# Summing the states of past steps ahead of a step's first jobs on TensorE, in a Mamba block followed by a mixture of experts

## The diff under test

In each step the first half's jobs move behind the sums of the even state of the step before, and, in the first step of a group, also behind the sums of its odd state. Nothing else is changed: the same instructions are done, with the same waits, and the second half's jobs stay last.

```diff
                     if odd and k % GROUP_STEPS != 1:
                         sum_states(*odd, 1, first)
-                    for kind, i, d in jobs_at(k, 0, past, last):
-                        fill(b, kind, i, d)
                     if even:
                         sum_states(*even, 0, first)
                     if even and k % GROUP_STEPS == 0:
                         sum_states(*even, 1, first)
+                    for kind, i, d in jobs_at(k, 0, past, last):
+                        fill(b, kind, i, d)
                     for kind, i, d in jobs_at(k, 1, past, last):
                         fill(b, kind, i, d)
                 rebase()
```

## What the kernel has to compute

```python
# x: (8, 512, 512) float32
xn = _rmsnorm(x, w_norm)
xs, res = jnp.split(xn @ W_in, 2, axis=-1)          # 2 x 1024 channels
xs = _silu(_depthwise_causal_conv(xs, conv_w, conv_b))   # 4 taps
xdbc = xs @ W_xp                                     # 128 + 16 + 16
delta = softplus(dt_r @ W_dt + b_dt)
# for each of 512 times t, 1024 channels d, 16 states n:
#   h = h * exp(delta * A) + delta * B * u ;  y = sum_n h * C
y = _selective_scan(xs, delta, A, B, C, D)           # + u * D
out = (y * _silu(res)) @ W_out + x
x = _layernorm(x + out)
# then 8 experts (hidden 352), top 2, and a shared expert:
x = _layernorm(x + _L0_ffn_ref(x, ...))
```

## The kernel as it stood

| | before |
|---|---|
| median of 3 runs | 2963.81 us (2962.18 to 2964.71) |
| the profiled execution's own time | 2964.35 us |
| its span in the profile | 2962.6 us |
| mean granted TensorE clock | 0.912 |
| TensorE busy (PE) | 2414.7 us, 82% |
| VectorE busy (DVE) | 2024.2 us, 68% |
| GpSimd busy (POOL) | 1990.3 us, 67% |
| ScalarE busy (ACT) | 1720.3 us, 58% |
| busy in 1050 to 1590 us, two sequences: PE / DVE / ACT / POOL | 460.91 / 469.28 / 407.27 / 478.61 us of 540 |

### Its profile

One profiled execution on the slowest core, in us unless ns is written; L12 is line 12 of the kernel. 1 busy time (PEld: TensorE's weight loads), 2 busy tenths in 40 slices (PEclk: granted clock), 3 DMA queues, 4 the chain that ended last, 5 costly groups with the idle time before them and its releaser, 6 DMA issues. The chain is left out here.

```text
span 2962.6 us, 31042 instructions
## 1 busy us (share of the span) xinstructions
PE 2414.7 (82%) x9769; PEld 1454.1 (49%) x9769; DVE 2024.2 (68%) x2349; ACT 1720.3 (58%) x2702; POOL 1990.3 (67%) x750
## 2 busy tenths in 40 slices
PE   7668778987887898788789778877867999999940
PEld 2344554554454455445445544544545566665520
DVE  2688988988888898888889888898852111111137
ACT  4767787787778678677867777777410121112112
POOL 0988997988889789888978888899601111111136
PEclk9789889998999999899899989988869999999975
DMA  3545554556455544555554554455346222211148
GB/s 121 161 150 161 179 175 152 164 168 191 145 173 174 169 158 163 184 158 171 167 176 154 168 177 167 156 160 184 113 162 239 65 67 68 64 64 65 64 135 298
DMA packets 188606, 446.48 MB, mean 151 GB/s; under 512 B 21784, under 2 KB 21912, under 8 KB 187160
## 3 DMA queue, kind: packets, MB, share of 16 engines
q1 hardware_dynamic: 158208, 373.70, 38.9%
q0 software_dynamic: 10800, 35.40, 3.9%
q10 hardware_dynamic: 19440, 35.40, 3.1%
HBM read 400.00 MB, written 44.42 MB: 150 GB/s over the span
## 5 line engine op out<-in xcount | busy, mean ns | idle before, releaser
L965 DVE TENSOR_TENSOR_SCAN v<-ps,v 128x512 f32<-128x512 f32 x1024 | 1200.1, 1206 | 118.6 <-ACT ps L663 99.8
L463 POOL TENSOR_TENSOR v<-du,b_bc 128x2048 f32<-128x2048 f32 x256 | 1160.9, 4539 | 149.8 <-PE ps L850 129.6
L663 ACT ACTIVATE ps<-delta,a_neg 128x512 f32<-128x512 f32 x1024 | 691.0, 690 | 295.5 <-DVE v L965 294.5
L803 PE MATMUL ps<-xn_t,w_in 128*128 128x512 f32 x1024 | 533.7, 671 | 151.2 <-DVE u L925 95.6
L850 PE MATMUL ps<-ident,v 128*128 128x128 f32 x4096 | 555.9, 285 | 85.0 <-POOL v L471 83.0
L850 PEld LDWEIGHTS ps<-ident,v 128*128 128x128 f32 x4096 | 499.2, 148 | 236.4 <-issue 136.8
L1213 POOL DMA_INDIRECT xg<-x_dram,got x71 | 67.5, 951 | 567.1 <-PE moe_ps L1293 476.4
L973 DVE TENSOR_TENSOR v<-v,ps 128x1024 f32<-128x1024 f32 x352 | 420.9, 1196 | 40.2 <-ACT ps L671 40.1
L471 POOL TENSOR_TENSOR v<-v,c_bc 128x1024 f32<-128x1024 f32 x160 | 377.7, 2361 | 59.9 <-DVE v L965 59.7
L803 PEld LDWEIGHTS ps<-xn_t,w_in 128*128 128x128 f32 x1024 | 211.2, 217 | 402.6 <-issue 241.0
L1302 PE MATMUL moe_ps<-w,xt 128*128 (+1 forms) x1200 | 373.9, 465 | 1.8 <-ACT xt L1391 1.5
(11 more groups left out here) (176 smaller groups left out, 2489.7 us busy)
## 6 DMA issues: line engine op xcount, KB each, us to landing
b_bc<-bc_rows_dram SPq DMA_DIRECT2D x256, 512.0 KB, 4.5
c_bc<-bc_rows_dram SPq DMA_DIRECT2D x512, 256.0 KB, 3.9
w_in<-w_in_dram SPq DMA_DIRECT2D x128, 256.0 KB, 2.9
y_rows_dram<-y ACTq DMA_DIRECT2D x71, 256.0 KB, 2.0
w<-w_dram SPq DMA_DIRECT2D x9, 1408.0 KB, 12.7
w_f<-w_f_dram SPq DMA_DIRECT2D x42, 256.0 KB, 6.3
x_in<-x_dram SPq DMA_DIRECT2D x8, 1024.0 KB, 7.6
acc<-x_dram SPq DMA_DIRECT2D x8, 1024.0 KB, 8.0
```

The source lines that it names most:

```text
L463: pool.tensor_tensor(v[:, k % RING_V], du[:, GW * g:GW * (g + 1)].unsqueeze(2).to_broadcast(each), b_bc[:, k % RING_BC].unsqueeze(1).to_br ...
L663: act.activation(da_ps[s % RING_DA][:], delta[:, blk], ACT.Exp, scale=a_neg[:, blk, state:state + 1]).then_inc(da_made, 1)
L803: last = pe.matmul(bank[:], w_in[:, n % W_RING, c], xn_t[:, c, :], start=c == 0, stop=c == KC - 1)
L965: dve.tensor_tensor_scan(h, da_ps[s % RING_DA][:], h, 0.0, ALU.mult, ALU.add).then_inc(scanned, 1)
```

## Forecast, written ahead of the run

VectorE, closely followed by GpSimd, was taken to carry the first 2,250 us. Six sequences gaining 2 to 2.5 us each, 12 to 15 us less small losses, gave 2950 us, range 2932 to 2969 us.

## On the chip

New time over old: 1.005, so close to no change.

| | before | after |
|---|---|---|
| median of 5 runs | 2962.9 us (2959.83 to 2964.71) | 2977.2 us (2975.16 to 2980.68) |
| ratio | | 1.005, 95% interval 1.0035 to 1.0065 |
| the profiled execution's own time | 2964.35 us | 2975.38 us |
| span / mean granted TensorE clock | 2962.6 us / 0.912 | 2973.6 us / 0.914 |
| busy PE / DVE / ACT / POOL, us | 2414.7 / 2024.2 / 1720.3 / 1990.3 | 2417.8 / 2027.4 / 1717.5 / 1990.5 |

A forecast was written before the change was run, and what follows sets the result against it.

The forecast's parts named there:

- the refill of GpSimd's ring in step 1: Step 1 of six sequences: skip and even sums move into the gap before the turn; GpSimd's refill about 3 us earlier.
- a fall of 20: Whole kernel: GpSimd's total wait for TensorE's sums, 129.6 us before, should fall by about 20 us.
- That 2 to 2.5 us of these 3 survive VectorE's stalls: Six sequences: of 3 us gained at step 1's refill, 2 to 2.5 stay; 6 times that is 12 to 15 us.
- That the `res` job of step 9 is quicker: Step 9: two sums fill the 3.76 us bank wait before the 6.70 us `res`; TensorE may leave at better clock.
- The small losses where a job is one sum late: `res` or `out` jobs now one sum late; taken off the 12 to 15 us gain, without a size of their own.
- The way to the other side: First-half jobs late by 0.9 to 1.9 us delay decays and scans 1.5 us in eight sequences: 2976 us; slower 0.15.

## Afterwards

### Why the prediction was wrong

The kernel took 2977.2 us against 2962.9, ratio 1.005 (1.0035 to 1.0065); forecast was 2950 us, a gain.

**The main cause of what was measured.** Jobs of the shared expert whose takers, ScalarE and VectorE, have no time to spare for them now come later, in six of eight sequences. (A job is a piece of work of TensorE beside the sums; its taker is the engine that empties its bank.) Two places carry most of the loss.

The first is the end of a sequence. Taking the new order back in step 30 alone, of a sequence's 32, gave 2969.8 us (ratio 1.0022, 1.0013 to 1.0031, against 1.005, 1.0035 to 1.0065, for the whole change), so by the medians about half of the 14.3 us came back. Before, a sum lay between the last `v` job and the first `down` job of the shared expert, inside a wait for VectorE. With the sum done earlier TensorE stands still there for 2.48 us instead of 1.61. In three of six sequences of the profiled execution its granted clock over the job then falls from 1.00 to 0.67, that is to 1.2 GHz for some two thirds of it, and the job takes 4.8 to 4.95 us instead of 3.25; before, this happened in none. The Trainium skill says in TensorE: Matmul & The Clock Gate, section What's actually happening, that "the default state is throttled, and activity releases the throttle"; the trace agrees in that the clock fell only behind the longer pause, though not behind each. The longer job alone is not what costs: with the new order in step 30 only, the job was long in five of six sequences and the kernel took 2964.0 us against 2962.6, not resolved. It costs because the next `down` job then also stands behind a sum. ScalarE waits 2.46 us for it, its decays come late, and VectorE loses 0.8 to 1.0 us in each sequence in which the clock fell; where it did not fall, VectorE gained 0.5 to 0.8 us, so that in this one execution the turns of sequences cost only 0.7 us net, where they gained 4.0 us with step 30 taken back. With the new order in steps 28 to 31 and 0 alone, where the clock fell in five of six, the kernel took 2969.3 us (ratio 1.0023, 1.0014 to 1.0032).

The second place is the `v` job of step 27. VectorE now waits 0.85 us for it and loses 0.97 us in each of six sequences, 5.8 us, the largest single part of the 11 us between the two profiled executions. With the new order in that step alone it was 0.5 us a sequence, and 2964.0 us in all (ratio 1.0009, 1.0 to 1.0018); the other 0.47 us comes from the new order in step 26, whose turns end that much later in the trace.

**The rest of the loss.** Steps 1 to 12 alone made 2966.5 us (1.0013, 1.0003 to 1.0022), steps 13 to 26 alone 2965.2 us (1.0005, not resolved). How much of these small parts is their own and how much comes from one another is open.

**That the refill of GpSimd's ring in step 1 comes about 3 us earlier: right.** GpSimd's wait at the refill fell from 3.85 to 1.01 us in the sequence shown, and its waits for the sums from 129.6 to 112.6 us in all (a fall of 20 was forecast).

**That 2 to 2.5 us of these 3 survive VectorE's stalls, in each of six sequences: the step that failed.** No net gain reached the time: with the new order in steps 1 to 12 alone the kernel was 3.8 us slower, not 12 to 15 faster. The earlier refill survived to the next refill only, which waited 5.33 us for its rows of B instead of 2.54; in total that wait grew from 19.8 to 39.8 us. The load of those rows stands on its queue behind a load of C rows, which waits for ScalarE to have copied the row before. But the queue is not the whole reason. With the load of B rows put first, the new order in steps 1 to 12 still gave no gain (2951.2 against 2947.8 us, a difference within the noise). VectorE then waited 6.3 us less for GpSimd (11.7 to 5.4 us) and 13.0 us more for ScalarE (252.2 to 265.2 us). In the kernel before, VectorE's waits for GpSimd are 18.6 us in the whole stage, and between steps 1 and 9 of the sequence shown there is none, so an earlier refill there had hardly anyone to help. The prediction took GpSimd's wait as VectorE's time. How much of the gain was never there, and how much a late `res` job in these steps took back, is open.

**That the `res` job of step 9 is quicker: right, and partly eaten, as was also said.** It took 3.70 instead of 6.70 us in the sequence shown, VectorE caught up by 3.0 us, and then waited 3.15 us for GpSimd instead of 1.44. What was not seen is the price in the step before: there a `res` job stands behind an odd sum that VectorE has yet to weigh. With the B rows first TensorE waited 3.75 us for it, and ScalarE 3.48 us for the job.

**The small losses where a job is one sum late: mis-sized.** They were taken off as a remainder and are the result, 14.3 us. The prediction looked for them in `res` and `out` jobs; the two places above are `v` and `down` jobs. The way to the other side that was named, jobs late by 0.9 to 1.9 us that delay ScalarE's decays and so VectorE's scans by 1.5 us in each of eight sequences, for 2976 us, had 15 in 100. It comes close in kind, and that its time nearly meets the measured 2977.2 us is in part luck: six sequences lost and not eight, VectorE waited for the `v` job itself, and the lower clock has no place in the way that was named. The trace of before held the warning: VectorE waited for `v` jobs already (7.5 us in 7 waits), and the `v` job of step 27 ended 0.14 us before VectorE came for it, so that any delay beyond that had to show.

### What to carry to other kernels

When work on an engine that keeps its program's order is reordered, look at each piece for the time between its end and the moment when its taker arrives. Pieces with microseconds of slack can move, pieces with none can't. The total of one engine's waits is no gain to be had: here 17 us less waiting for the sums brought nothing, while 19.8 us less waiting for B rows came with 14.7 us. Ask who waits for that engine next, and what else the change moves. A piece of work that fills a pause is worth keeping there even if it could run earlier: taken away, the pause grows and the next job may start at the lower clock.

### What the runs showed of the hardware that was not expected

- Of two pauses of TensorE at the same place, 1.61 or 1.62 us left it at full clock in six of six sequences, in each of seven kernels. Pauses of 2.29 to 2.48 us brought it down for the next job in some sequences only: three of six in one kernel, five of six in two others. The job took 3.25 us or 4.8 to 4.95 us.
- At another place the granted clock over a `res` job was 0.55 behind a pause of 3.76 us (the job took 6.70 us) and 1.00 behind one of 1.26 us (3.70 us). A sum held up at a group's start can cost the job behind it its clock as well: the `res` job of step 8 ran at 0.63 and took 5.68 us where TensorE had waited 3.75 us for that sum, and at 1.00 in 3.60 us where the job went first.
- The order of two loads on one queue was worth as much as all of the changed order on TensorE: with the load of B rows ahead of the load of C rows, which waits for ScalarE, the kernel before became 14.7 us faster (2947.8 us, ratio 0.9946, 0.9932 to 0.9959). GpSimd's wait for these rows fell from 19.8 us to nothing that the trace lists, VectorE's wait for GpSimd from 18.6 to 11.7 us, and ScalarE's wait for its own stores, on another queue, from 42.0 to 34.7 us.
